# A state-space layer with a routed feed-forward on one core: taps and silus of the first batch in two halves of the tokens, and the router's products of the last batch between gate and up products

**Profiler page.** The page is one execution under the profiler, slowest core; times in us unless marked ns, Lnnn a source line. Parts: engine busy times, 40 slices in busy tenths (PEclk is TensorE's granted clock), DMA queues, the critical chain, the costliest instruction groups (busy, mean ns, idle before and its releaser), DMA issues.

```text
span 682.5 us, 12677 instructions
## 1 busy us (share of the span) xinstructions
PE 631.8 (93%) x3888; PEld 548.8 (80%) x3889; DVE 417.4 (61%) x844; ACT 328.7 (48%) x693; POOL 227.0 (33%) x243
## 2 busy tenths in 40 slices
PE   7878989998999888999899999889999999999992
PEld 7657878877877766978788888779999999999992
DVE  4867788888877863777768656644344334334440
ACT  4754673684495444223556536444344444443441
POOL 2015146235416520003771100234254353435431
PEclk8989999999999999999899999989999999999997
DMA  7020000000000003501387885522734546643321
GB/s 242 1 102 14 9 10 17 8 9 11 14 1 16 15 17 113 246 0 59 117 343 296 313 311 176 170 32 46 261 50 133 186 94 215 190 132 54 46 26 21
DMA packets 23108, 70.24 MB, mean 103 GB/s; under 512 B 4032, under 2 KB 15296, under 8 KB 21280
## 3 DMA queue, kind: packets, MB, share of 16 engines
q1 hardware_dynamic: 14560, 59.53, 23.1%
q0 software_dynamic: 8512, 10.26, 9.3%
HBM read 44.54 MB, written 25.24 MB: 102 GB/s over the span
## 4 chain that ended last, share of the span: by engine, by line
PE 58%; DVE 9%; ACT 4%; issue 3%; DMA 2%; POOLq 0%; DVEq 0%; POOL 0%; ACTq 0%
PE bank L1332 16%; PE bank L1334 16%; PE bank L1333 16%; PE bank L1685 3%; DMA whole<-experts_dram 2%; DVE gate L987 2%; PE bank L1450 2%; DVE ring L1217 2%; ACT hh L642 1%; PE bank L1659 1%; DVE hl L989 1%; PE bank L1433 1%; PE bank L1441 1%; DVE res L1094 1%; PE bank L1425 1%
## 5 line engine op out<-in xcount | busy, mean ns | idle before, releaser
L517 POOL DMA_INDIRECT out_dram<-ry,slot_rows x39 | 61.8, 1584 | 110.3 <-ACT ry L791 76.6
L1332 PE MATMUL bank<-ring,xsh 128*128 x234 | 87.3, 373 | 3.1 <-DVE xsl L1277 2.8
L1334 PE MATMUL bank<-ring,xsl 128*128 x234 | 83.7, 358 | 0.0
L1333 PE MATMUL bank<-ring,xsh 128*128 x234 | 83.4, 357 | 0.0
L775 ACT ACTIVATE rg<-bank 128x256 f32<-128x256 f32 (+1 forms) x117 | 40.8, 349 | 80.8 <-PE bank L1334 79.2
L1291 DVE TENSOR_TENSOR rh<-rg,bank 128x256 f32<-128x256 f32 (+1 forms) x117 | 44.0, 376 | 56.3 <-ACT rg L775 56.3
L507 POOL DMA_INDIRECT pair<-xn_d,slot_token x39 | 38.2, 980 | 102.7 <-PE bank L1659 70.5
L1281 DVE TENSOR_TENSOR rhl<-bank,rhh 128x512 fp32r<-128x512 f32 x39 | 26.9, 690 | 62.3 <-ACT rhh L780 62.3
L1332 PE MATMUL bank<-x2h,ring 128*128 128x512 f32 (+1 forms) x160 | 64.1, 400 | 0.0
L1333 PE MATMUL bank<-x2l,ring 128*128 128x512 f32 (+1 forms) x160 | 63.1, 394 | 0.0
L1334 PE MATMUL bank<-x2h,ring 128*128 128x512 f32 (+1 forms) x160 | 62.9, 393 | 0.0
(11 more groups left out here) (253 smaller groups left out, 1696.5 us busy)
## 6 DMA issues: line engine op xcount, KB each, us to landing
whole<-experts_dram SPq DMA_DIRECT2D x8, 1920.0 KB, 9.1
split_d<-ring SPq DMA_DIRECT2D x16, 960.0 KB, 6.1
ring<-split_d SPq DMA_DIRECT2D x4, 3840.0 KB, 12.2
ahead_of<-experts_dram SPq DMA_DIRECT2D x2, 1920.0 KB, 11.2
xn_d<-xn SPq DMA_DIRECT2D x16, 128.0 KB, 1.7
out_dram<-res SPq DMA_DIRECT2D x4, 512.0 KB, 9.0
res<-u_dram SPq DMA_DIRECT2D x1, 1536.0 KB, 9.4
w_in_s<-w_in_dram SPq DMA_DIRECT2D x1, 776.0 KB, 6.7
```

What stands on the lines that cost most here:

```text
L517: pool.indirect_dma_start(out_d, bass.IndirectOffsetOnAxis(ap=slot_rows[:, n:n + 1], axis=0), ry[:, n % 2, :], None, bounds_check=(TILES + ...
L1332: pe.matmul(out, ah, bh, start=start, stop=False)
L1333: pe.matmul(out, ah, bl, start=False, stop=False)
L1334: return pe.matmul(out, al, bh, start=False, stop=stop)
```

**Old kernel.**

| quantity | before |
| --- | --- |
| median time of 3 runs (lowest, highest) | 681.53 us (679.88, 681.79) |
| profiled execution, time | 684.24 us |
| profiled execution, span | 682.5 us |
| TensorE (PE) busy | 631.8 us (93%) |
| TensorE weight loads (PEld) busy | 548.8 us (80%) |
| VectorE (DVE) busy | 417.4 us (61%) |
| ScalarE (ACT) busy | 328.7 us (48%) |
| GpSimd (POOL) busy | 227.0 us (33%) |
| mean granted TensorE clock over the span | 0.982 of full speed |

**Computes.**

```python
x = L0_attn_u                                        # 4 x 512 x 256
x = x + attn(layernorm(x), W_in, conv_w, conv_b, dt_bias, A_log, D, norm_w, W_out)
x = x + ffn(layernorm(x), w_router, wg, wu, wd, sg, su, sd)

def attn(u, ...):
    zxbcdt = u @ W_in.T
    z, xBC, dt_raw = split(zxbcdt, [512, 1280])      # z 512, xBC 768, dt 8 columns
    xconv = conv_b + sum(xpad[:, w:w + L, :] * conv_w[:, w] for w in range(4))   # 4 taps
    x, B, C = split(silu(xconv), [512, 640])
    dt = softplus(dt_raw + dt_bias)
    y = scan(x, B, C, dt, A) + x * D                 # a segment-sum scan over chunks, 8 heads of 64
    yg = y * silu(z)
    return (yg * rsqrt(mean(yg * yg) + eps) * norm_w) @ W_out.T

def ffn(x, ...):
    scores = sigmoid(x @ w_router.T)                 # 8 experts, the best 2 of each token
    out = sum over the 2 chosen of weight * ((silu(x @ wg.T) * (x @ wu.T)) @ wd.T)
    return out + sum over 2 shared of (silu(x @ sg.T) * (x @ su.T)) @ sd.T
```

**Modification.** For batch 0 the taps are computed in two halves of 256 tokens (`half_taps`), and so are the silus (`half_silu`). The first half stands where the whole stood. The second half, with the statistics and the normalisation of batch 1 on VectorE, goes behind `scores` of chunk 1, within the mixer's c = 0; the z products and silus of the chunks 2 and 3 move behind the first segments on TensorE and into c = 0 on ScalarE. `woutl` is computed in c = 1. On VectorE the steps of dt stand ahead of the taps that used to precede them, and on ScalarE so does the logarithm of dt. W_in is laid out in two contiguous parts, and the second is loaded after two small tensors. The idle products before `front_dt` go from 6 to 20.

In the last batch `gate_up` can issue gate and up products apart: the first tile's gate products, then the router's, then the up products, then any second tile. ScalarE copies the logits ahead of `hidden`. The last piece of the first shared expert's weights is split at the start of c = 6. After the mixer, `add_shared(0, 0)` stands ahead of `score()`.

```diff
...
@@ -39,7 +40,7 @@
 
 HALF1, DOWN0, DOWN1 = KT, KT + 1, KT + 2
 FAR = 8192.0
-IDLE = (16, 6)
+IDLE = (16, 20)
 MASKED = -float(2 ** 100)
 
 
@@ -82,7 +83,8 @@
             return mamba.enter_context(nc.sbuf_tensor(name, shape, dt))
 
 
-        w_in_s = mb("w_in_s", [P, KT, DIN])
+        w_in_s = mb("w_in_s", [P, KT * DIN])
+        w_rest, w_z = w_in_s[:, 0:REST].rearrange("p (k n) -> p k n", k=KT), w_in_s[:, REST:].rearrange("p (k n) -> p k n", k=KT)
         w_out_s = mb("w_out_s", [P, XT, DM])
         zero = mb("zero", [P, DM])
         later = mb("later", [P, P])
...
@@ -311,10 +314,10 @@
         @block.sync
         def _(sp_):
             sp_.dma_start(res[:, 0:CH, :], res_dram(u_in)[:, 0:CH, :]).then_inc(u0_loaded, 16)
-            sp_.dma_start(w_in_s[:, :, DI:], w_in_d[:, :, DI:]).then_inc(w_in_loaded, 16)
-            sp_.dma_start(w_in_s[:, :, 0:DI], w_in_d[:, :, 0:DI]).then_inc(w_z_loaded, 16)
+            sp_.dma_start(w_in_s[:, 0:REST], w_in_d[:, 0:REST]).then_inc(w_in_loaded, 16)
             sp_.dma_start(conv_s[:], conv_d).then_inc(small_loaded, 16)
             sp_.dma_start(head_s[:], head_d).then_inc(small_loaded, 16)
+            sp_.dma_start(w_in_s[:, REST:], w_in_d[:, REST:]).then_inc(w_z_loaded, 16)
             sp_.dma_start(norm_s[:], norm_d).then_inc(small_loaded, 16)
             sp_.dma_start(router_s[:], router_d).then_inc(small_loaded, 16)
             sp_.dma_start(w_out_s[:], w_out_d).then_inc(w_out_loaded, 16)
...
@@ -565,6 +568,14 @@
                 if not isinstance(b, int) or b:
                     act.wait_ge(yg_ready, CH * (b - 1) + c + 1)
                 act.activation(zs[:, c, :], rot(Z0 + c)[:], ACT.Silu).then_inc(zs_ready, 1)
+
+            def half_silu(half, first=0, end=CF):
+
+                lo = half * SEQ // 2
+                for m in range(first, end):
+                    act.wait_ge((half_step, conv_step)[half], 6 * (m // 2) + 5 + m % 2)
+                    part = xcs[0][:, m, lo:lo + SEQ // 2]
+                    act.activation(part, part, ACT.Silu).then_inc((half_ready, xc_ready)[half], 1)
 
             def front_silu(b, first, end):
                 for m in range(first, end):
@@ -647,6 +658,9 @@
             def mixer(b, more):
                 for c in range(CH if more else CH + 3):
                     one, three_, nxt = behind(b, c, 1), behind(b, c, 3), ahead(b, c, more)
+                    if c == CH + 2:
+                        act.wait_ge(attn_ps, TILES)
+                        split_shared(0, PIECES - 1)
                     if more and c == 3:
                         front_cs_high(b + 1)
                         front_sums(b + 1)
@@ -667,16 +681,19 @@
                             products(*nxt)
                         if three_:
                             second_turned(*three_)
-                    if not more:
-                        for i in EARLY.get(c, ()):
-                            hidden(0, 0, i, True)
-                        if c < PIECES - 1:
-                            if c == 0:
-                                act.wait_ge(stage_loaded[0], 16)
-                                act.wait_ge(z_ps, CH * BATCH)
-                            split_shared(0, c)
+                    if not more and c < PIECES - 1:
+                        if c == 0:
+                            act.wait_ge(stage_loaded[0], 16)
+                            act.wait_ge(z_ps, CH * BATCH)
+                        split_shared(0, c)
+                    if b == 0 and c == 0:
+                        front_z(0, 2)
+                        front_z(0, 3)
+                        half_silu(1, 0, 4)
                     if more and c == 0:
                         front_turned(b + 1)
+                    if b == 0 and c == 0:
+                        half_silu(1, 4, CF)
                     if more and c == 1:
                         for m in range(0, 2):
                             front_feature(b + 1, m)
@@ -695,12 +712,15 @@
                         front_z(b + 1, 3)
                     if three_:
                         router_logits(*three_)
+                    if not more:
+                        for i in EARLY.get(c, ()):
+                            hidden(0, 0, i, True)
                     if more and c == 1:
                         front_feature(b + 1, 2)
 
             front_turned(0)
             act.wait_ge(w_z_loaded, 16)
-            act.activation(winh[:, :, 0:DI], w_in_s[:, :, 0:DI], ACT.Copy).then_inc(wz_split, 1)
+            act.activation(winh[:, :, 0:DI], w_z, ACT.Copy).then_inc(wz_split, 1)
             act.wait_ge(small_loaded, 64)
             act.activation(neg_a[:], a_log, ACT.Exp).then_inc(nega_ready, 1)
             act.wait_ge(w_out_loaded, 16)
@@ -708,17 +728,17 @@
                 act.activation(w_out_s[:, f, :], w_out_s[:, f, :], ACT.Copy, scale=norm_s[:, f:f + 1]).then_inc(wout_scaled, 1)
             act.wait_ge(wout_scaled, XT)
             act.activation(wouth[:], w_out_s[:], ACT.Copy).then_inc(wout_split, 1)
+            front_exp(0)
             front_feature(0, 0)
             front_feature(0, 1)
-            front_exp(0)
+            front_log(0)
             for m in range(2, CF):
                 front_feature(0, m)
-            front_log(0)
-            for z in range(CH):
-                front_z(0, z)
             front_cs_high(0)
             front_sums(0)
-            front_silu(0, 0, CF)
+            front_z(0, 0)
+            front_z(0, 1)
+            half_silu(0)
             decays(0, 0, 0)
             products(0, 0)
             front_exps(0)
@@ -747,10 +767,6 @@
                     for m in parts[i] if i < len(parts) else ():
                         part_high_of(m // 4, m % 4)
 
-            act.wait_ge(attn_ps, TILES)
-            act.wait_ge(x1_ready, TILES)
-            act.wait_ge(z_ps, CH * BATCH)
-            split_shared(0, PIECES - 1)
             for i in range(2):
                 act.wait_ge(xn2_saved[i], 16 * TILES // 2)
             act.wait_ge(route_step, 1)
@@ -854,6 +870,21 @@
                                                  ALU.mult, ALU.add).then_inc(conv_step, 1)
 
 
+            def half_taps(half, m2):
+
+                lo = half * SEQ // 2
+                step = (half_step, conv_step)[half]
+                for j, w in enumerate(range(TAPS - 2, -1, -1)):
+                    for i in range(2):
+                        m = 2 * m2 + i
+                        if j == 0:
+                            dve.wait_ge(acc0_ready, m + 1)
+                        else:
+                            dve.wait_ge(step, 6 * m2 + 2 * (j - 1) + i + 1)
+                        part = xcs[0][:, m, lo:lo + SEQ // 2]
+                        dve.scalar_tensor_tensor(part, xp[:, m, w + lo:w + lo + SEQ // 2], conv_w(m, w), part,
+                                                 ALU.mult, ALU.add).then_inc(step, 1)
+
             def front_dt_in(b):
                 dve.wait_ge(dt_ps, b + 1)
                 part = rot(DT)[:, 0:2 * CH * HEADS].rearrange("p (c i h) -> p c i h", c=CH, i=2)
@@ -996,7 +1027,9 @@
             def mixer(b, more):
                 for c in range(CH if more else CH + 3):
                     one, two, three_, nxt = behind(b, c, 1), behind(b, c, 2), behind(b, c, 3), ahead(b, c, more)
-                    if more and c == 0:
+                    if c == CH + 2:
+                        split_low(0, PIECES - 1)
+                    if more and c == 0 and b:
                         front_norm(b + 1)
                     if 0 < c < CH:
                         from_state(b, c)
@@ -1028,6 +1061,16 @@
                             split_low(0, c - 1)
                         for i in EARLY.get(c, ()):
                             gated(0, 0, i)
+                    if b == 0 and c == 0:
+                        half_taps(1, 0)
+                        dve.wait_ge(u_loaded, 16)
+                        front_stats(1)
+                        half_taps(1, 1)
+                        front_norm(1)
+                        half_taps(1, 2)
+                    if b == 0 and c == 1:
+                        dve.wait_ge(wout_split, 1)
+                        dve.tensor_tensor(woutl[:], w_out_s[:], wouth[:].bitcast(F32), ALU.subtract).then_inc(wout_split, 1)
                     if more and c == 0:
                         front_low(b + 1)
                     if more and c == 1:
...
@@ -1066,21 +1109,17 @@
             dve.wait_ge(table_ready, 11)
             dve.tensor_copy(seg_col[P // 2:P], of_head[P // 2:P].rearrange("p (h o) -> p h o", o=1).broadcast_to([P // 2, HEADS, P])).then_inc(diag_ready, 1)
             dve.tensor_copy(seg_row[0:P // 2], of_chunk[0:P // 2].rearrange("p (c o) -> p c o", o=1).broadcast_to([P // 2, CH, P])).then_inc(diag_ready, 1)
-            front_taps(0, 0)
             front_dt_log(0)
-            front_taps(0, 1)
+            half_taps(0, 0)
             front_dt(0)
-            front_taps(0, 2)
+            half_taps(0, 1)
             front_segments(0)
```

(51 more changed lines are left out.)

**Forecast.** The prediction took VectorE to pace the first batch up to y1 of chunk 1 and TensorE to limit the last batch. It summed 681.5 + 3.3 - 3.9 = 680.9 us, range 676.0 to 685.5.

**Effect.** The edit cost 1.4% of the run time.

| quantity | before | after |
| --- | --- | --- |
| median time | 681.5 us (4 runs, 679.88 to 681.79) | 691.59 us (4 runs, 689.97 to 692.01) |
| ratio after to before | | 1.0135, 95% interval 1.0102 to 1.0167 |
| profiled execution, time and span | 684.24 and 682.5 us | 689.97 and 688.2 us |

The change made the kernel slower by 10.1 us. The two profiled executions differ by less, 5.7 us, because the one of before was 2.7 us slower than its median and the one of the changed kernel 1.6 us faster than its own. What sets them apart from their medians are short stretches at a lower clock of TensorE, to which the experiments come.

The account below looks back on a forecast made before the run.

Parts of the forecast that it names:

- The prediction's premise: First batch, from VectorE's tables to the first y1 of chunk 1: VectorE is nearly always busy and TensorE waits for it.
- The first mt, forecast at 36.5 us: First batch: half the taps and silus leave the path, so this step starts some 6.5 us earlier, instead of at 43.0.
- the stretch from the first mt to y1, forecast at 21.5 us: First batch: returning half taps, statistics and normalisation queue on VectorE, lengthening the way to chunk 1's y1 from 11.7 us.
- the loss at y1, forecast at 3.3: Chunk 1 of the first batch: y1 begins near 58.0 instead of 54.7 us, 1.6 us of it from cutting taps.
- The 18 half taps: VectorE, behind the second mt of the first batch: the second halves of the taps return there and take 6.9 us.
- The normalisation: VectorE, behind the second mt: it filled waits before, now stands in line, 1.38 us; TensorE's next-batch turn waits for it.
- The price of the cut, estimated at 0.38 us a half tap: VectorE, first batch: half-tap time estimated from 4.06 us for six full ones; cutting taps in two costs 1.6 us fixed.
- a rival of 3 us: First batch: the clock falls in TensorE's long wait, total about 684 us; no separate chance, slower overall 0.25.
- The last batch, forecast at -3.9 us: TensorE's waits for logits, the last weight split and before a turn shrink by 1.3 + 1.3 + 1.3 us, reaching the end.
- The prediction's case without a loss at y1: VectorE's idle time behind the first mt absorbs the half taps, total 677.5 us; no separate chance, faster overall 0.39.
- The idle products at the start: TensorE at the kernel's start: longer idle products should keep the clock up; counted within the 36.5 us, without their own size.

**Why the prediction was wrong.**

**The main cause.** The first batch's part of the change, taps and silus in halves and the work moved behind the second mt, makes VectorE reach the first y of chunk 1 (y1) later, and TensorE, which first needs the normalisation from the same queue, stood still for 10.45 us in one piece. y1 began at 61.70 us instead of 54.74; at the mixer's first residual the changed kernel was 8.4 us behind and at the last mt 8.6 us (241.9 against 233.3). With the last batch's part of the change alone, and so without any of the first batch's, the kernel took 683.3 us against 680.2 of the kernel before, and y1 began at 53.7 us. Counted on VectorE, from 13.1 us to y1 it was busy for 15.35 + 18.18 = 33.5 us instead of 21.06 + 10.15 = 31.2, and idle for 15.1 us instead of 10.4. So 2.3 us are more work and 4.7 us more idle time. The largest piece of that idle time, 5.11 us, is a wait for TensorE, which had late z products to do ahead of those for the state. The prediction's premise, that VectorE is nearly always busy from its tables to y1, didn't hold before either: it was busy for 30.5 of 38.6 us there.

**The first mt, forecast at 36.5 us: right.** It began at 36.89 us, 6.1 us earlier than before. In two kernels that start as the one before does, the first mt came at 42.0 and 41.8 us instead of 43.0, so about 1 us of the 6.1 is chance of the profiled execution of before, and measured against them y1 is 8 us late and not 7. None of the saving reached the end, since the work came back before the next point that paces.

**The step that failed: the stretch from the first mt to y1, forecast at 21.5 us.** It took 24.8 us, and so the loss at y1, forecast at 3.3 us, was 7.0. The sum has no term for the z products of the chunks 2 and 3, which the change puts on TensorE between the first mt and the products for the state: 12 products, nearly all at half clock. The state came 6.3 us behind mt. With all z products back ahead of the first segments it came 2.85 us behind mt, and the stretch took 21.3 us. So this missing term is 3.5 us and covers the whole gap of 3.3. About 2 us of it, as an estimate, is the half clock: ten products followed each other at 0.43 us instead of 0.23. Two further sizes were missed. The 18 half taps took 2.46 + 3.44 + 2.45 = 8.35 us, not 6.9. The normalisation took 2.82 us, not 1.38. These 2.9 us more were made up by luck: `woutl` (1.22 us) and 1.47 us of idle time ahead of the normalisation had stood in the old 11.7 us, and the sum didn't take them out. Taps and normalisation grew while GpSimd was busy: its work from 52.6 to 57.4 us overlaps the slow taps (3.44 us for six, against 2.46 before) and the slow normalisation. The Trainium skill, in "SBUF — State Buffer", section "SBUF: two separate sides", calls the port pair that VectorE and GpSimd share "an **exclusive lock**, not a bandwidth split". The trace agrees in kind: the same six instructions took 2.45 us again at 58.1 us, with GpSimd idle. No run here isolates that lock.

**The price of the cut, estimated at 0.38 us a half tap: close.** Six took 2.46 us, 0.41 each, while six whole ones take 4.06, so halving the columns saved 39% of an instruction and not 50. For 36 of them in place of 18 whole ones (12.2 us) that is 2.6 us more, where the prediction had 1.6. The Trainium skill, in "VectorE: DVE Perf Modes", in its section on the TRN2 errata, says that SBUF-source instructions pay a fixed latency each and that many small tiles pay it per tile. That agrees with these durations. With statistics, normalisation and z products put back and the cut kept, the half taps formed one block of 8.77 us, y1 came 4.3 us later than without the first batch's part, and the time was 692.9 us. That is the whole loss, without the two moves. The moved `woutl`, the order of dt and the loads of W_in were still in that kernel, so that the cut alone is enough is likely but not shown.

**Behind y1 the prediction counted nothing, and the clock only as a rival of 3 us.** The stage from y1 to the first residual took 16.9 us instead of 15.5. At full clock and with TensorE's waits filled it still took 16.7 us, so this 1.4 us isn't the clock; the trace points at `woutl`, which now takes 2.06 us of VectorE in this stage, ahead of the next batch's dt and taps, though no run puts it back. The clock decides what happens when the delay is undone. With statistics and normalisation put back, y1 came 4.75 us earlier, but TensorE then worked for 13.6 us without a break at half clock, and the kernel took 692.0 us, no less than the changed one. Idle products in the two waits ahead of it removed that half clock, took the next stage from 21.7 to 16.7 us and brought the last mt 4.2 us forward; the whole time was 689.5 us, 2.5 us less on another chip, with intervals that overlap. In the changed kernel itself the clock did fall in TensorE's long wait, as the rival has it, but TensorE worked for only 3.7 of those 10.2 us and y1 came after them, so there the loss is mostly the delay.

**What half clock costs over the whole kernel** is an estimate. Half-clock time is span x (1 - mean clock) / 0.5: about 30.3 us at the changed kernel's usual 0.978 and 16.3 to 17.6 us at the 0.988 and 0.987 that are commonest before. Over the 13 executions of before in each of the two timed groups, a straight line through span against half-clock time rises 0.52 and 0.37 us for each us. So an estimate for the 13 us more is 5 to 7 us of the 10.1. That is a correlation and not a clean division, since half clock during a wait costs nothing, and 6 us of the 13 lay in TensorE's long wait. It also explains why the two profiled executions differ by only 5.7 us: the one of before had about 24 us at half clock, more than its usual, and the changed kernel's 26.6 us, less than its usual.

**The last batch, forecast at -3.9 us: the direction held in one execution, the size was wrong.** The waits for the logits, for the last split piece and ahead of the last turn are gone, but TensorE met the next ones: 3.8 us for the residual, of which the prediction had foreseen one part, and 1.7 us for ScalarE's x2h. The net is 68.9 to 67.5 us, -1.4, and even that is luck of the profiled execution: in seven other kernels with the same code in that stretch the clock fell once or twice, and it took 69.0 to 70.8 us. Moreover two short waits with a projection between them (1.26 and 0.67 us) became one of 2.51 us. In the kernel with this part alone the clock fell twice behind such waits, the stretch took 70.8 us, and the time was 683.3 us; with idle products in its waits the clock stayed full, the stretch took 67.5 us, and the time was 680.2 us, the same as before within its interval (0.9948 to 1.0043). The prediction's case without a loss at y1, 681.5 less these 3.9 us, is 677.6 and not 677.5.

**The idle products at the start: right in kind.** The half clock from 13.4 to 20.2 us is gone, and ScalarE takes the first feature tile at 17.43 instead of 18.86 us. That is part of the 6.1 us. The two kernels with the old start had only 3.4 us of half clock there.

**What stays open.** Filling the 10.45 us wait of the changed kernel with 36 idle products, which left 2.41 us of it, made the kernel slower, 697.4 us. So the half clock and the wait can't be told apart there, and idle products are no general cure. How the 10.1 us divide exactly between delay and half clock isn't settled, nor whether the last batch's part alone is slower: its interval is 0.999 to 1.0075. The share of the moved `woutl` and of the other small moves was not measured by a run.

**What to carry to other kernels.**

Work that is split to shorten the way to one result must not come back as a block ahead of the next result that paces: count the pacing engine's busy and idle time up to that second point, in both orders. Before moving work out of an engine's idle time, look at what fills that time afterwards; here VectorE's idle time up to y1 grew by 4.7 us, and its largest piece, 5.11 us, was a wait for TensorE, which had been given work that could have come later. On TensorE add waits up by their longest piece, not only by their sum, and read the granted clock behind them: with the last batch's part alone a smaller sum of waits, with one piece of 2.52 us, came with two stretches at half clock and cost more.

**What the runs showed of the hardware.**

The half clock came 1.4 us behind the end of a single wait of 2.52 us amid dense matmuls, and it lasted 3.4 us; the two dips in that stretch cost 3.3 us together (70.8 against 67.5 us). It need not come: in the changed kernel's profiled execution the same wait, 2.51 us, left the clock full. In waits of about 10.5 us in one piece the clock fell before they ended, for 10.2 us in one kernel and 23.9 us in another. Half clock also lasted while TensorE worked: 13.6 us without a break behind waits of 2.87 and 4.21 us, and 16.7 us behind the wait of 10.54 us. A normalisation of four 128 x 256 tiles on VectorE took 1.38 us with GpSimd idle, and 2.82 and 3.70 us in two kernels in which GpSimd worked at the same time.
